# Three row blocks by halving and one by striking out, in the first batch of a fused decoder

### What does this kernel compute?

```python
sim = jnp.einsum('bhnd,bhmd->bnm', Q, K) / (jnp.sqrt(jnp.float32(d)) * H)
k = max(1, int(n * TOP_K_RATIO))                  # 153 of 512
topk_vals = jax.lax.top_k(sim, k)[0]
threshold = topk_vals[:, :, -1:]
sparse_mask = (sim >= threshold).astype(sim.dtype)
A_learned = jax.nn.sigmoid(sim) * sparse_mask
A_learned = (A_learned + jnp.swapaxes(A_learned, -1, -2)) * 0.5
```

### What was edited?

In batch 0, row block 1 of the next batch goes from striking out to halving. VectorE strikes 20 rounds in place of 40, each of the 32 counts covers three row blocks in place of two, and so do the decisions and the last pass in `threshold`. The scratch tile of the signs keeps two buffers, so the third Sign stands behind a drain of ScalarE. Batches 1 and 2 keep their search as it was.

```diff
-STRUCK = (TC, TC - 2, TC - 2, TC - 2)
+STRUCK = (TC, TC - 3, TC - 2, TC - 2)
...
     if b == 0:
-        return 1, (1, 1, 1, 0), (1, 1, 1, 2), 1
+        return 0, (1, 0, 1, 0), (0, 1, 0, 1), 1
...
                 for t in range(STRUCK[k], TC):
+                    if t - STRUCK[k] == 2:
+                        act.drain()
                     if i == 0:
-                        ins = A(signs[:, t - 2, :], tk[:, t, :], ACT.Sign, accum_out=cnt[:, t:t + 1])
+                        ins = A(signs[:, t % 2, :], tk[:, t, :], ACT.Sign, accum_out=cnt[:, t:t + 1])
                     else:
-                        ins = A(signs[:, t - 2, :], tk[:, t, :], ACT.Sign, bias=cand[:, t:t + 1].bitcast(F32),
+                        ins = A(signs[:, t % 2, :], tk[:, t, :], ACT.Sign, bias=cand[:, t:t + 1].bitcast(F32),
                                 scale=sgn[:, t:t + 1], accum_out=cnt[:, t:t + 1])
                 ins.then_inc(s_cnt, 1)
...
-            rows = slice(TC - 2, TC)
-
             def decide(k):
                 i = decided[k]
                 p = HALVINGS - 1 - i
+                rows = slice(STRUCK[k], TC)
```

### Where does the old version spend its time?

How to read it: one execution, slowest core, us unless ns; L and a number is a source line. 1 busy time by engine, 2 the same in 40 slices (tenths; PEclk the granted TensorE clock), 3 DMA queues, 4 the chain that set the end, 5 groups by cost and what they waited for, 6 DMA issues and landing times.

```text
span 1937.6 us, 22082 instructions
## 1 busy us (share of the span) xinstructions
PE 1788.9 (92%) x7392; PEld 1281.7 (66%) x7392; DVE 1331.3 (69%) x2651; ACT 979.2 (51%) x2022; POOL 692.7 (36%) x465
## 2 busy tenths in 40 slices
PE   8898988898988999999999999999999999999797
PEld 3343466676756776776766877777758877777576
DVE  7997787878887678877876598887864444344412
ACT  6565365666644456656634464665632344345231
POOL 4668334535563424424412232332312222222022
PEclk9998999999999999999998999999989999999899
DMA  8765544254374734233254533323434342332340
GB/s 311 259 240 201 217 157 175 77 178 163 131 282 153 267 118 169 87 147 147 88 217 153 212 109 147 141 93 147 173 132 156 149 152 87 131 135 87 126 173 22
DMA packets 37841, 305.64 MB, mean 158 GB/s; under 512 B 4560, under 2 KB 4944, under 8 KB 20064
## 3 DMA queue, kind: packets, MB, share of 16 engines
q1 hardware_dynamic: 35136, 285.31, 39.5%
q10 hardware_dynamic: 2592, 18.93, 2.7%
HBM read 229.77 MB, written 74.45 MB: 157 GB/s over the span
## 4 chain that ended last, share of the span: by engine, by line
PE 57%; DVE 15%; ACT 8%; POOL 7%; DVEq 6%; issue 3%; DMA 2%; ACTq 0%; POOLq 0%; SPq 0%
PE ps L1365 13%; PE ps L1366 12%; PE ps L1367 12%; PE ps L1410 7%; PE ps L1442 5%; POOL sh L539 3%; DVE qk L952 2%; DVEq L112 2%; PE ps L1507 2%; PE ps L1357 2%; DVE PrPT L976 2%; DVE m L109 1%; DMA ws<-in_wset 1%; DVE cand L1007 1%; DVE wkv L1066 1%
## 5 line engine op out<-in xcount | busy, mean ns | idle before, releaser
L1365 PE MATMUL ps<-xh,w 128*128 128x512 f32 x768 | 303.8, 396 | 6.3 <-ACT rc L861 2.7
L1366 PE MATMUL ps<-xl,w 128*128 128x512 f32 x768 | 299.3, 390 | 0.0
L1367 PE MATMUL ps<-xh,w 128*128 128x512 f32 x768 | 299.3, 390 | 0.0
L539 POOL TENSOR_TENSOR sh<-sh,rope 128x512 f32<-128x512 f32 x128 | 187.7, 1467 | 276.8 <-ACT sh L747 225.8
L756 ACT ACTIVATE PrPT<-ps,nmax 128x128 f32<-128x128 f32 (+3 forms) x256 | 132.5, 526 | 129.1 <-DVE nmax L968 128.1
L1365 PE MATMUL ps<-w,oh 128*128 128x512 f32 x448 | 185.8, 415 | 12.3 <-POOL ol L560 12.0
L1410 PE MATMUL ps<-qk 128*128 128x128 f32 (+3 forms) x512 | 174.4, 461 | 19.6 <-DVE qk L952 19.6
L711 ACT ACTIVATE signs<-tk,cand,sgn 128x512 bf16<-128x512 f32 x186 | 150.6, 815 | 72.2 <-DVE cand L1007 62.3
L560 POOL TENSOR_TENSOR ol<-of,oh 128x512 fp32r<-128x512 f32 x64 | 85.9, 1350 | 270.3 <-ACT oh L879 270.2
L555 POOL TENSOR_TENSOR ol<-of,oh 128x512 fp32r<-128x512 f32 x64 | 83.0, 1297 | 274.5 <-ACT oh L772 274.5
L1442 PE MATMUL ps<-PrPT,Vg 128*128 128x512 f32 (+3 forms) x512 | 156.4, 449 | 26.4 <-ACT PrPT L760 23.2
(11 more groups left out here) (191 smaller groups left out, 3662.8 us busy)
## 6 DMA issues: line engine op xcount, KB each, us to landing
w<-w_scratch SPq DMA_DIRECT2D x78, 2048.0 KB, 7.9
w_scratch<-w SPq DMA_DIRECT2D x18, 2048.0 KB, 10.2
ws<-in_wset SPq DMA_DIRECT2D x36, 512.0 KB, 5.5
kvr_scratch<-h SPq DMA_DIRECT2D x48, 256.0 KB, 4.9
w_scratch<-w ACTq DMA_DIRECT2D x6, 2048.0 KB, 12.3
wkv<-kvr_scratch SPq DMA_DIRECT2D x16, 768.0 KB, 4.9
qk<-in_wset ACTq DMA_DIRECT2D x10, 512.0 KB, 6.2
sim_scratch<-simst SPq DMA_DIRECT2D x4, 1024.0 KB, 9.9
```

What stands on the lines that cost most here:

```text
L539: tt(sh[:, a, :], sh[:, a, :], rope[:, 1, :], ALU.mult).then_inc(s_rs, 1)
L1365: mm(dst, ah, bh, start=start, stop=False, skip_group_check=True)
L1366: mm(dst, ah, bl, start=False, stop=False, skip_group_check=True)
L1367: ins = mm(dst, al, bh, start=False, stop=stop, skip_group_check=True)
```

### How long did it take before?

| | |
|---|---|
| time, median of 3 runs | 1944.36 us (1940.56 to 1947.83) |
| the profiled execution, its time | 1939.38 us |
| its span | 1937.6 us |
| TensorE (PE) busy | 1788.9 us (92%) |
| VectorE (DVE) busy | 1331.3 us (69%) |
| ScalarE (ACT) busy | 979.2 us (51%) |
| GpSimd (POOL) busy | 692.7 us (36%) |
| from 350 to 450 us: PE, DVE, ACT busy | 89.94, 84.04, 67.45 us |
| Sign of a row block, one | 813 ns, and 187 ns to read the accumulator |

### What was expected?

TensorE was taken as busiest, its gaps mostly behind ScalarE's copy of transposed probabilities and VectorE's normalisation. Four groups at 1.8 us each added 7 us to 1944.36 us, giving 1951 us, range 1941 to 1960.

### Did it help?

The kernel now needs 0.68% more time.

| | before | after |
|---|---|---|
| time, median of 6 runs | 1941.69 us (1939.89 to 1947.83) | 1955.18 us (1954.12 to 1958.72) |
| ratio after / before | | 1.0068, 95% interval 1.0051 to 1.0086 |
| the profiled execution, its time | 1939.38 us | 1954.28 us |
| its span | 1937.6 us | 1952.5 us |
| TensorE (PE) busy | 1788.9 us | 1804.2 us |

The change costs 13.5 us by the medians. VectorE is 28.5 us less busy and ScalarE 28.7 us more: the exchange of work took place as intended. TensorE does the same instructions as before and is still busy 15.3 us longer. (The forecast stood on 1944.36 us, the median of the first three runs of before; six runs give 1941.69 us.)

A forecast was written before the change was run, and what follows sets the result against it.

The forecast's parts named there:

- slower by over 0.5%: Outcome class for the whole kernel's time: given chance 0.34, against 0.58 for within 0.5% and 0.08 for faster.
- the sum per group: Each first-batch group of heads: 0.9 + 0.9 + 1.2 - 1.2 = 1.8 us later.
- each of the two counts: ScalarE counts directly ahead of the copies that release TensorE's L1442, at heads 0 and 3: 0.9 us later each.
- the strike ahead of head 1's normalisation: VectorE, once per group: stands on the path, so removing it returns 1.2 of its 1.4 us.
- The counts at the start of a group: ScalarE counts "start" and "keys": together push VectorE's decision, then exponents and head 0's maxima, about 1.2 us later.
- The four other strikes of a group: VectorE: four of five strikes removed per group stand where it would wait anyway, so removing them returns nothing.
- Four groups, 7 us: First batch: each of four groups 1.8 us later, together 7 us.
- The last pass of the threshold: Additional pass in `threshold`: costs at most 1 us, so nothing was added.
- The prediction's way to a faster kernel: VectorE's freed time shrinks the 12.9 us normalisation wait, counts slip into ScalarE's idle time: 1939 us; faster by over 0.5%, 0.08.

### Why was the prediction right in direction and range, and short in size?

The forecast was 1951 us, slower, within 1941 to 1960 us. Measured were 1955.18 us. The rise was 13.5 us where the sum had 7, and slower by over 0.5%, held for less likely than a change within it, is what came. That 1951 lies as near as it does is in part luck: it was added to a time before of 1944.36 us, 2.7 us above the 1941.69 us of six runs.

**The main cause.** In the first batch each of the 32 counts on ScalarE covers three row blocks in place of two. The longer counts cost where they stand ahead of the ScalarE copies of the transposed probabilities that TensorE waits for. These are two of the eight counts of a group of heads, one at head 0 and one at head 3. With row block 1 left out of these 8 of the 32 counts of batch 0, the kernel took 1942.47 us against 1941.56 before (ratio 1.0001); and with one Sign and its drain added to these 8 counts of the kernel before, all else kept, it took 1951.98 us (ratio 1.0046). TensorE's wait for that copy rose from 14.4 to 28.8 us in batch 0.

**The step that failed: the sum per group left out TensorE's clock.** It put down each of the two counts at 0.9 us. That was right for the wait: the third Sign with its drain took 0.98 us, and 8 of them left out shortened the wait by 7.8 us. But as gaps of 1.26 and 2.31 us in the second group became 3.42 and 3.51, the granted clock fell to the lower of its two levels behind them (a mean of 0.67 over 5 us behind the first), and the eight matmuls that came next took together 3.81 and 4.05 us instead of 2.40. That is 3 us in the second group, more than the two Signs. Over the four groups the same 1249 matmuls kept TensorE busy for 10.3 us longer, of 12.2 us by which the groups grew. Not all of that can be had back: 8 additional matmuls in each such gap kept the granted clock at 1.00 in the second and third group, brought the matmuls behind the gaps there back to between 2.40 and 2.43 us, and the kernel to 1951.99 us, 3.2 us below the kernel after (4.7 us by the ratios to before), while TensorE's waits for VectorE's normalised probabilities and rotated queries and keys rose from 9.7 to 16.7 us. What the higher clock gave back is about half to 70% of the 6.5 us by which the sum fell short.

**A second step that failed: the strike ahead of head 1's normalisation was not on TensorE's path.** The sum had 1.2 us back per group from its removal. In the kernel whose clock was kept up by additional matmuls, without this strike, TensorE waited 0.84 us for head 1's normalisation in the second and in the third group, as long as before with the strike (in the first and fourth 1.23 and 1.20 us, for 1.49 us both). VectorE's first two scalings of that normalisation started 1.6 us sooner behind head 0's matmuls in the second group, and took 3.67 us in place of 2.07. And with all 40 strikes back in the kernel after, head 1's transposes waited for no normalisation in any group. With the clock kept at 1.00 the second and third group lasted 80.61 and 81.28 us for 77.53 and 78.18 before, 3.1 us more each: that is the sum per group without this return, 0.9 + 0.9 + 1.2 = 3.0 us. (In the third group of before the granted clock was 0.98.)

**The counts at the start of a group: right.** They were to push VectorE's decision ahead of the mixer's exponents and of head 0's maxima 1.2 us later; it came 1.33 us later, and head 0's maxima 1.57 us.

**The four other strikes of a group: worth nothing, as said, but for one.** With all 40 strikes back in the kernel after, TensorE waited 2.59 us for the normalisation of head 3 in the first group. With 20 it didn't wait there, and in the kernel before it waited 2.24 us. At the other heads its waits for the normalisation stayed within 0.4 us, or were shorter. The time was 1959.17 us, 4.0 us above the kernel after by the medians and 1.5 us by the ratios, with intervals that overlap; so of the 28.5 us that VectorE was relieved of, a few at most reached the time.

**"Four groups, 7 us" treated the groups as equal.** They grew by 0.2, 4.7, 6.0 and 1.3 us, and had not been equal before (84.15, 77.53, 78.18 and 81.80 us). In the first one the matmuls of head 3 already ran at the lower clock in the kernel before (4.07 us in the chain of waits at 323.31), so there the fall was no new cost, and the wait of 2.24 us just named went away. In the fourth TensorE was busy for 2.6 us longer and idle for 1.3 us less; why wasn't isolated.

**The last pass of the threshold: rightly left out.** It grew by 0.67 us, from 3.18 to 3.84 us, and VectorE waited 1.75 us for TensorE right after it. The stretch of the experts is 1.8 us longer nevertheless (135.84 for 134.02 us). The eight matmuls that bring in the experts' biases took 3.69 us before and 5.04 us after. With one Sign added to 8 counts, and no change to the threshold, they took 5.02 us as well, and in the three other kernels with the threshold of after 5.54, 4.44 and 4.37 us. That points to the clock once more; it was only read from the traces, and not tested.

**The prediction's way to a faster kernel** was that the counts would slip into ScalarE's idle time while the normalisation's wait shrank. The second half happened (12.9 to 6.6 us), but mostly not by the freed time: with all 40 strikes back beside the longer counts the wait was still only 8.9 us. The first half did not, at the two places that count.

### What carries over to other kernels?

Moving work from a busy engine to a less busy one is priced at the places where it lands, not by the two busy times: here two of eight places per group carried a loss as large as the whole, and leaving the new work out of them made it vanish, while what was gained and lost elsewhere balanced. Where the landing place makes TensorE wait, the gap is to be read together with the granted clock and the length of the matmuls that follow it, before and after. And a removed piece pays only where the waiting engine then waits less. To see that an engine's operation starts earlier isn't enough: the first scalings behind the removed strike started 1.6 us sooner and took 1.6 us longer, and TensorE waited as long as before.

### What did the runs show of the hardware that was not expected?

- The length of a gap doesn't settle whether the clock falls behind it. The matmuls that weigh the values (L1442 before) took 4.01 us after a gap of 2.44 us (the third Sign left out of two counts per group) and 3.96 us after 2.23 us (one Sign added to the kernel before), but 2.40 us after 3.26 us (the same kernel) and 2.40 us after 3.50 us (all 40 strikes). So a kernel gained or lost 1.6 us and more at such a gap for reasons that lie elsewhere: with all 40 strikes back the second group was 1.6 us behind the kernel after by head 1 and level with it at its end (82.16 for 82.19 us), by the clock alone. An edit of that size can't be judged from one group.
- Additional matmuls made the kernel faster: 64 of them in batch 0, in gaps where TensorE had nothing to do, took 3.2 us off the time (1955.18 to 1951.99 us).
- Signs of 128x512 with an accumulator follow each other every 0.80 us on ScalarE, the read of the accumulator being hidden; one behind a drain starts 0.98 us after the one before.
- VectorE's two scalings of 128x128 ahead of head 1's transposes took 0.55 us with all strikes back in the kernel after, 2.07 us before and 3.67 us with the clock kept up. In the last two they ended 0.15 us behind GpSimd's operation that writes `ol`. Where they took 0.55 us, no GpSimd operation ran beside them. What links the two wasn't tested.
